# Batch 1's row transposes moved into later down projections, high activations written by ScalarE, own tiles for the second norm's constants

### Which function is being tuned?

```python
def ref(x, adj, ...):                     # x: 16 x 512 x 384, adj: 16 x 512 x 512, 8 heads of 48
    q, k, v = split_heads(x @ wq + bq), split_heads(x @ wk + bk), split_heads(x @ wv + bv)
    attn = softmax(q @ k.T * 48 ** -0.5 + adj)
    h = rmsnorm(x + (attn @ v) @ wo + bo, alpha1, gamma1)      # alpha * x * rsqrt(mean(x * x) + 1e-6) + gamma
    ff = silu(h @ w1 + b1) @ w2 + b2                           # 384 -> 1536 -> 384
    y = rmsnorm(h + ff, alpha2, gamma2)
    return layernorm(x + y)                                    # eps 1e-5
```

### What was edited?

Five things are done. `alpha2` and `gamma2` get tiles of their own, and are loaded four steps into the feed-forward part instead of when the first norm of batch 1 is done. The transposes of chunk `c` are issued in the middle of down projection `c + 1` of batch 0 instead of behind down projection `c`. ScalarE and VectorE handle the transposed chunk of a tile before that tile's sum instead of behind its square or sum. For batch 1 ScalarE applies silu twice to each block, first into the high part (fp32r) and then into the float32 buffer, and VectorE's cast is left out. GpSimd adds `gamma2` to the residual rows of batch 0 tile by tile, not to all four tiles ahead of the first norm.

```diff
--- before.py
+++ after.py
@@ -139,6 +139,7 @@
         ctx_rows = sb("ctx_rows", [P, QT, D])
         ctxT = sb("ctxT", [P, DC, 2, N], F32R)
         bias_b, alpha_b, gamma_b = sb("bias_b", [P, D]), sb("alpha_b", [P, D]), sb("gamma_b", [P, D])
+        alpha2_b, gamma2_b = sb("alpha2_b", [P, D]), sb("gamma2_b", [P, D])
         neg_max = sb("neg_max", [P, 2, QT, HALF + 1])
         bqs, bks, b1c = sb("bqs", [P, PAIRS]), sb("bks", [P, PAIRS]), sb("b1c", [P, FC])
         sq_sum, mean_sq, rstd = sb("sq_sum", [P, QT]), sb("mean_sq", [P, QT]), sb("rstd", [P, QT])
@@ -363,6 +364,9 @@
                     if s == STEP_OF[last] + 1:
                         sp.wait_ge(scores_read, 2 * (AT_UNIT[last] + 1))
                         load_adj_k(1, i)
+                if s == FF_FIRST + 4:
+                    for dst, src in ((alpha2_b, alpha2), (gamma2_b, gamma2)):
+                        sp.dma_start(dst[:], src.rearrange("(o n) -> o n", o=1).broadcast_to([P, D])).then_inc(ff_consts_loaded, 16)
                 if s == FF_FIRST + 10:
                     sp.wait_ge(res_biased, QT * B)
                     sp.dma_start(bias_b[:], b2.rearrange("(o n) -> o n", o=1).broadcast_to([P, D])).then_inc(b2_loaded, 16)
@@ -371,9 +375,6 @@
             sp.wait_ge(res_ready, QT * B)
             sp.wait_ge(res_biased, QT * B)
             sp.dma_start(x_res[:], rows(x, 0)).then_inc(ff_x_loaded, 16)
-            wait_h(sp, B - 1, QT - 1)
-            for dst, src in ((alpha_b, alpha2), (gamma_b, gamma2)):
-                sp.dma_start(dst[:], src.rearrange("(o n) -> o n", o=1).broadcast_to([P, D])).then_inc(ff_consts_loaded, 16)
             for b in range(B):
                 for tt in range(QT):
                     if b == 1 and tt == 0:
@@ -466,14 +467,14 @@
             for tt in range(QT):
                 rms(1, tt)
 
-            def finish_x(b):
+            def finish_x(b, tt):
                 pool.wait_ge(ff_x_loaded, 16 * (b + 1))
-                for tt in range(QT):
-                    pool.tensor_tensor(x_res[:, tt, :], x_res[:, tt, :], gamma_b[:], ALU.add).then_inc(x_biased, 1)
+                pool.tensor_tensor(x_res[:, tt, :], x_res[:, tt, :], gamma2_b[:], ALU.add).then_inc(x_biased, 1)
 
             pool.wait_ge(ff_consts_loaded, 32)
             for b in range(B):
-                finish_x(b)
+                for tt in range(QT if b == B - 1 else 1):
+                    finish_x(b, tt)
 
                 for n in range(QT * b, QT * (b + 1) if b < B - 1 else QT * b):
                     tt = n % QT
@@ -481,6 +482,8 @@
                     pool.tensor_scalar(mean_sq[:, tt:tt + 1], sq_sum[:, tt:tt + 1], RMS_EPS, 1.0, ALU.add, ALU.mult).then_inc(ff_mean_ready, 1)
                     pool.wait_ge(ff_mean_ready, n + 1)
                     pool.tensor_tensor(rstd[:, tt:tt + 1], mean_sq[:, tt:tt + 1], minus_half[:], ALU.pow).then_inc(ff_rstd_ready, 1)
+                    if tt + 1 < QT:
+                        finish_x(b, tt + 1)
                     pool.wait_ge(mv_ready, n + 1)
                     pool.tensor_scalar(var_eps[:, tt:tt + 1], mean_var[:, tt, 1:2], LN_EPS, 1.0, ALU.add, ALU.mult).then_inc(var_ready, 1)
                     pool.wait_ge(var_ready, n + 1)
@@ -575,6 +578,10 @@
                 act.wait_ge(up_done, FC * b + f + 1)
                 if b or f >= 2:
                     act.wait_ge(act_lo, FC * b + f - 1)
+                if b == B - 1:
+                    if f == 0:
+                        act.wait_ge(down_done, QT * b)
+                    act.activation(acth[:, f, :], up_ps[f % 3][:], ACT.Silu, bias=b1c[:, f:f + 1]).then_inc(act_hi, 1)
                 act.activation(act_f[:, f % 2, :], up_ps[f % 3][:], ACT.Silu, bias=b1c[:, f:f + 1]).then_inc(silu_done, 1)
 
             for s in range(FIRST, FF_FIRST):
@@ -597,6 +604,8 @@
                     act.activation(warm_up[:], eps[:, 0:1], ACT.Sqrt)
                 for tt in range(QT):
                     n = QT * b + tt
+                    if b == 0 and tt < DC:
+                        transposed(1, tt, hT_ps[tt % 2])
                     act.wait_ge(sum_ready, n + 1)
                     act.activation(down_ps[n % len(down_ps)][:, 0:D], h_rows[:, b, tt, :], ACT.Square, scale=D ** -0.5,
                                    accum_out=sq_sum[:, tt:tt + 1]).then_inc(ff_squared, 1)
@@ -605,8 +614,6 @@
                         act.activation(mean_sq[:, tt:tt + 1], sq_sum[:, tt:tt + 1], ACT.Sqrt, bias=eps[:, 0:1]).then_inc(root_ready, 1)
                         act.wait_ge(mv_ready, n + 1)
                         act.activation(var_eps[:, tt:tt + 1], mean_var[:, tt, 1:2], ACT.Sqrt, bias=eps[:, 1:2]).then_inc(root_ready, 1)
-                    if b == 0 and tt < DC:
-                        transposed(1, tt, hT_ps[tt % 2])
 
         @block.vector
         def _(dve):
@@ -711,14 +718,15 @@
                 dve.wait_ge(silu_done, FC * b + f + 1)
                 if b and f == 0:
                     dve.wait_ge(down_done, QT * b)
-                dve.tensor_copy(acth[:, f, :], act_f[:, f % 2, :]).then_inc(act_hi, 1)
+                if b < B - 1:
+                    dve.tensor_copy(acth[:, f, :], act_f[:, f % 2, :]).then_inc(act_hi, 1)
                 dve.wait_ge(act_hi, FC * b + f + 1)
                 dve.tensor_tensor(actl[:, f, :], act_f[:, f % 2, :], acth[:, f, :].bitcast(F32), ALU.subtract).then_inc(act_lo, 1)
 
             def finish(b, tt):
                 n, row, weighted = QT * b + tt, h_rows[:, b, tt, :], ctx_raw[:, tt % 2, 0:D]
                 dve.wait_ge(sum_ready, n + 1)
-                dve.tensor_tensor(weighted, row, alpha_b[:], ALU.mult).then_inc(ff_scaled, 1)
+                dve.tensor_tensor(weighted, row, alpha2_b[:], ALU.mult).then_inc(ff_scaled, 1)
                 if b == B - 1:
 
                     dve.wait_ge(root_ready, 2 * tt + 1)
@@ -930,6 +938,10 @@
 
                         pe.wait_ge(squared, QT + n)
                     for f in range(FC):
+                        if b == 0 and tt and f == FC // 2:
+                            if tt - 1 >= 2:
+                                pe.wait_ge(hT_lo, DC + tt - 2)
+                            transpose_h(1, tt - 1, hT_ps[(tt - 1) % 2])
                         if b == 0 and tt == 0 and f % W2_ROWS == 0:
                             pe.wait_ge(*w_split(W1_PIECES + f // W2_ROWS))
                         if tt == 0:
@@ -938,10 +950,6 @@
                             last = pe.matmul(down_ps[n % len(down_ps)][:, 0:D], a[:, f, cols], w[:, f, :], start=(f == 0 and k == 0),
                                              stop=(f == FC - 1 and k == 2))
                     last.then_inc(down_done, 1)
-                    if b == 0 and tt < DC:
-                        if tt >= 2:
-                            pe.wait_ge(hT_lo, DC + tt - 1)
-                        transpose_h(1, tt, hT_ps[tt % 2])
 
 
 # ---- launch: eight cores, each with its own batches; the weights repeated ----
```

### What does the profiler show before the change?

How to read it: one execution, slowest core, us unless ns; L and a number is a source line. 1 busy time by engine, 2 the same in 40 slices (tenths; PEclk the granted TensorE clock), 3 DMA queues, 4 the chain that set the end, 5 groups by cost and what they waited for, 6 DMA issues and landing times. The chain is left out here.

```text
span 276.9 us, 3641 instructions; the slowest of 8 cores (271.0 to 276.9 us)
## 1 busy us (share of the span) xinstructions
PE 257.1 (93%) x1304; PEld 187.2 (68%) x1304; DVE 195.1 (70%) x392; ACT 119.1 (43%) x217; POOL 78.1 (28%) x98
## 2 busy tenths in 40 slices
PE   6869999999999999999989999997899988999990
PEld 5646755555555565565625778897899867899990
DVE  4459777776978678887988399797145679744444
ACT  3352466455454546457587753523011213341111
POOL 3001257010100103520853291076072276100000
PEclk9799999999999999999999999999799997999998
DMA  6799104012113103031224043500500112000010
GB/s 151 192 228 279 54 0 115 2 39 76 40 38 77 38 2 78 8 116 57 57 58 161 11 116 116 142 0 8 165 0 28 57 44 102 0 2 0 32 53 28
DMA packets 13857, 19.17 MB, mean 69 GB/s; under 512 B 1824, under 2 KB 10528, under 8 KB 13840
## 3 DMA queue, kind: packets, MB, share of 16 engines
q1 hardware_dynamic: 13216, 16.78, 21.6%
q0 software_dynamic: 624, 2.17, 2.8%
HBM read 17.38 MB, written 1.57 MB: 68 GB/s over the span
## 5 line engine op out<-in xcount | busy, mean ns | idle before, releaser
L675 DVE CUSTOM_DVE_ANT_0 score_ps<-score_ps,adj_q 128x512 f32<-128x512 f32 x64 | 43.1, 714 | 23.3 <-PE score_ps L861 23.2
L685 DVE TENSOR_TENSOR probs<-score_ps,adj_k 128x512 f32<-128x512 f32 x64 | 41.1, 683 | 1.2 <-PE score_ps L861 1.2
L562 ACT ACTIVATE probs<-probs 128x512 f32<-128x512 f32 x64 | 37.3, 624 | 9.8 <-DVE probs L685 9.7
L875 PE MATMUL ctx_ps<-probs,values 128*64 128x512 f32 x128 | 34.5, 617 | 1.4 <-ACT ctx_raw L567 0.8
L405 POOL TENSOR_TENSOR values<-values,gamma_b 128x384 f32<-128x384 f32 x8 | 8.2, 1022 | 80.1 <-ACT values L536 59.6
L716 DVE TENSOR_TENSOR actl<-act_f,acth 128x512 fp32r<-128x512 f32 x24 | 21.6, 901 | 0.8
L714 DVE CAST acth<-act_f 128x512 fp32r<-128x512 f32 x24 | 16.7, 694 | 7.4 <-ACT act_f L578 7.4
L861 PEld LDWEIGHTS score_ps<-k_hi,q_hi 49*128 49x128 f32 x64 | 6.0, 183 | 22.4 <-DVE probs L685 15.0
L938 PE MATMUL fill_ps<-w2h,acth 128*128 128x384 f32 x60 | 20.8, 347 | 0.0
L938 PE MATMUL fill_ps<-w2h,actl 128*128 128x384 f32 x60 | 20.8, 347 | 0.0
L938 PE MATMUL fill_ps<-w2l,acth 128*128 128x384 f32 x60 | 20.7, 346 | 0.0
(11 more groups left out here) (156 smaller groups left out, 578.0 us busy)
## 6 DMA issues: line engine op xcount, KB each, us to landing
raw_ff<-in_L_gnn_w_dram SPq DMA_DIRECT2D x12, 384.0 KB, 3.5
adj_q<-in_adj_dram SPq DMA_DIRECT2D x8, 256.0 KB, 5.0
adj_k<-in_adjT_dram SPq DMA_DIRECT2D x8, 256.0 KB, 7.9
x_in<-in_xT_dram SPq DMA_DIRECT2D x6, 256.0 KB, 9.5
x_res<-in_x_dram POOLq DMA_DIRECT2D x2, 768.0 KB, 6.1
x_res<-in_x_dram SPq DMA_DIRECT2D x2, 768.0 KB, 5.4
out_dram<-h_rows SPq DMA_DIRECT2D x8, 192.0 KB, 1.9
x_res<-in_L_gnn_wv_dram SPq DMA_DIRECT2D x1, 576.0 KB, 9.2
```

The costliest lines, as they stand in the source:

```text
L562: act.activation(probs[:, slot, h, :], probs[:, slot, h, :], ACT.Exp).then_inc(exp_done, 1)
L675: dve.tensor_tensor_reduce(out=score_ps[u % 2][h][:], in0=score_ps[u % 2][h][:], in1=adj_q[:, i, :], scale=-1.0, scalar=BIG, op0=ALU.add, ...
L685: dve.tensor_tensor(probs[:, x_no % PROB_SLOTS, h, :], score_ps[u % 2][h][:], adj_k[:, i, :], ALU.add)\
L875: last = pe.matmul(ctx_ps[HALF * h:HALF * (h + 1), :], values[:, b, kc, 2 * pair + h, :], probs[:, x_no % PROB_SLOTS, h, :], start=(kc == ...
```

### How long did it take before?

| | before |
|---|---|
| time, median of 3 runs | 280.16 us (279.49 to 280.17) |
| the profiled execution's own time | 278.7 us |
| its span on the slowest core (core 7) | 276.9 us |
| spans of all cores | 271.0 to 276.9 us |
| busy on core 7: TensorE, VectorE, ScalarE, GpSimd | 257.1, 195.1, 119.1, 78.1 us |
| first up projection of batch 1 starts | 216.83 us |

### What was expected?

The prediction took TensorE to bound the kernel, with one gap ahead of each of two busy stretches; 2.8 us (first gap) + 1.4 us (clock dip) + 1.0 us (second gap) = 5.2 us saved gave 275.0 us, range 272.5 to 277.6 us.

### Did it help?

Change in run time: -1.2%.

| | before | after |
|---|---|---|
| time, median of 21 runs each | 280.02 us | 277.65 us |
| ratio, with its 95% interval | | 0.9876 (0.9847 to 0.9906) |
| profiled execution's own time | 278.7 us | 278.88 us |
| its slowest core (core 7) | 276.9 us | 277.1 us |
| median of its cores, die 0 and die 1 | 273.7, 275.3 us | 270.3, 271.6 us |

The kernel became faster: 0.9876 x 280.02 = 276.6 us, 3.5 us less. The ratio compares undisturbed executions only, so it is not that of the two medians. The execution that was profiled is one of the changed kernel's longer ones (278.88 us, where most runs lie between 274.3 and 278.2 us), and its length comes from one core: cores 0 to 6 took 268.9 to 273.0 us, core 7 took 277.1.

The account below looks back on a forecast made before the run.

Parts of the forecast that it names:

- The first gap of 2.8 us goes: Before batch 1's first row transposes: moved into the next down projection, they come at 195.3 us, ending TensorE's 2.8 us wait.
- the way to the other side: Constant loads among weight pieces delay h of batch 1 by 3 us; second gap 6 us, clock dips: 281 us; slower 0.04.
- Most of the dip of 1.4 us goes: Granted clock 0.87 behind the first gap, TensorE busy 11 us from 197 to 208: most of 0.13 x 11 = 1.4 us goes.
- the sum: Feed-forward part: 2.8 us first gap, 1.4 us clock dip and 1.0 us second gap, 5.2 us in all, all on the path.
- Each tile takes about 5 us, and some 0.9 us of the second gap stay: VectorE on batch 0 starts near 198, ends near 221 us; sixth up projection's silu near 223.8; 0.9 of 1.92 us stay.
- the 1.0 us in the sum: At the sixth up projection of batch 1: the second gap's share of the gain, with some 0.9 of 1.92 us staying.
- VectorE's cast counts at this one gap: Up projections of batch 1, sixth one's wait: VectorE has only actl left per block, without the 1.24 us cast.

### Why the time fell, and where the prediction was off

**The main cause.** TensorE stood still less in the feed-forward part, where it waited ahead of the first row transposes of batch 1 (the first gap) and ahead of the sixth up projection of batch 1 (the second gap): on a usual core its waits there fell from 2.84 + 1.54 + 0.84 + 0.28 = 5.5 us to 1.74 us, and the median core from 274.95 to 270.8 us on one chip. Two limits had held it, one behind the other. First, the transposes of batch 1 waited for h, the normed rows of batch 1; later, the up projections of batch 1 waited for VectorE, which could not start on batch 0 before the constants of the second norm had landed (a wait of 5.1 us with the transposes moved alone) and then waited 2.8 us more in its first tile, behind GpSimd's four gamma additions, where the changed kernel has 1.0 us. Each of the two parts of the change alone mostly moves the wait and does not end it. With the transposes moved alone the kernel took 277.87 us against 278.82 (ratio 0.9974, interval 0.9940 to 1.0007): the first gap is gone, and a typical core waits 1.1 + 2.9 us later. With everything but the moved transposes it took 277.78 us (0.9975, 0.9938 to 1.0012): the second gap is gone, and the first is 2.9 to 4.0 us on seven cores and 7.1 us on one. With both it takes 0.9876 of the time. The median core gained 0.9 us with the transposes moved alone, 1.7 us with everything but them, and 4.15 us with both (the last on another chip). What the early constants and the spread gamma additions give each was not measured.

**"The first gap of 2.8 us goes": right on most cores, wrong on the slowest one of the profile.** The prediction took this gap from core 7; on the other cores it had been 0.8 to 2.7 us. Behind the change it was 0 to 0.8 us on seven cores. On core 7 it was 4.1 us, because the broadcast loads of alpha2 and gamma2, issued between the weight pieces, held up the fifth piece of w2; ScalarE's copy of it as the high part, its split, came 8.9 us behind that of the fourth, against 2.7 us before. The prediction named this as the way to the other side, and took it for unlikely; in this execution it comes on every core to some degree (3.8 to 5.2 us on the other seven, 2.5 to 3.5 before), in a second one on most (2.9 to 5.4 us), and it is large on few. With the two loads issued behind the last piece the split was at 2.5 to 3.4 us on seven of eight cores, and no core had a first gap; with six loads at the early place it was at 11.4 to 19.9 us and the kernel took 283 us and more. What the two early loads cost is small and not settled: the two kernels ran on two chips, and against the kernel before on its chip the median core gained 4.15 us with them and 4.6 us without, 0.45 us apart; in the kernel's time the ratios 0.9878 and 0.9855 have intervals that overlap. None of 48 cores took over 274 us without them and 4 of 48 with them, but at least two of these four were late by a low clock at their start and not by a piece.

**"Most of the dip of 1.4 us goes": this dip was not there on a usual core, and another one went that the sum had left out.** The prediction took the dip of the slowest core behind the first gap, a granted clock of 0.87 between 197 and 208 us, for all; only core 1 had one too (0.92), and six cores had 1.00. Core 0 had a clock of 1.00 from 185 to 236 us before and after, behind gaps of 1.5 and 2.8 us. And on core 7 the gap of 4.1 us brought a deeper dip, 0.51 from 197 to 204 us and 0.69 from 197 to 208 us, so that there this term had the wrong sign. Behind the second gap the prediction had read a dip as well, and put nothing for it into the sum. Four of the eight cores had it, with 0.94 from 208 to 236 us, which is some 0.06 x 28 = 1.7 us by estimate; in the changed kernel all eight have 1.00. With VectorE's cast put back, and a second gap of 2.65 us, seven of the eight have 0.94 or 0.88 again. So the shorter second gap gives more than its own length.

**"Each tile takes about 5 us, and some 0.9 us of the second gap stay": the size was off.** The gap was 1.92 us on the slowest core and is 1.72 to 1.74 us on every core now, where some 0.9 us had been predicted; on a usual core it fell from 2.84 us, by 1.1 us, close to the 1.0 us in the sum. VectorE's third and fourth tile take 5.7 and 5.6 us: the gamma additions of GpSimd, which now run tile by tile beside VectorE, stretch one operation of the third tile from 0.62 to 1.38 us, and the additions of b2 the last operation of the fourth from 0.48 to 1.16 us. The prediction had counted the bare operations, though the fourth tile took 5.6 us before the change too, with its last operation at 1.17 us. An earlier start of VectorE cannot help any more: it takes the third transposed chunk ahead of the third tile's sum, and waits for it. The Trainium skill's SBUF — State Buffer, Who interferes with whom, says that a VectorE instruction with two inputs in SBUF contends with a GpSimd instruction that reads SBUF; the 1.38 us beside a gamma addition and 0.62 us without one agree with it. That VectorE's cast counts at this one gap was right: with the cast back the gap was 2.65 us, 0.9 us more, and no later block waited.

**What the sum left out.** Four of the eight cores had further waits of 0.7 to 1.2 us in the first up projections of batch 1, for the last transposed chunk and for a silu. The slowest core had none, and the prediction read that core alone. They went as well, since the chunk is now transposed half a down projection before it is needed and handled ahead of the sum.

**The sum.** Of the predicted 2.8 + 1.4 + 1.0 = 5.2 us, 3.5 us came in the kernel's time; the median core gained 4 us. The time is that of the slowest of eight cores, and which core that is changes: before, it was one with a long first gap and two dips of the clock; after, it is one with a late piece, which the change itself brings, or one whose clock was low at the start (0.67 and 0.71 between 10 and 30 us on a core of 274.9 us, where others took 268.2 to 268.8 us), on which the change does not bear. So the 276.6 us measured lie above the 275.0 us predicted, within its range. That they lie so near is in part luck: the sum was read from one core, counted a dip that most cores did not have, and left out the waits and the other dip that went.

### What carries over to other kernels?

Where an engine waits twice, look behind the first wait for who sets the second: here either part of the change alone gave 0.3%, which its interval does not tell from nothing, and both together 1.2%. A tile of its own for a constant lets its load be early, but the load should not be put between transfers that are themselves waited for; here there was room for it behind the last of them. Read the gaps on every core before a gain is summed: the slowest core's are not those of a usual one, and what leaves the slowest core leaves another in its place.

### What did the runs show of the hardware?

- A broadcast load of 192 KB to 128 partitions costs more than its size: it landed 4.3 us after its issue between weight pieces on core 0 of the changed kernel and 6.8 and 8.2 us after it on core 7, 2.9 and 3.3 us where it was issued behind the last piece, and 6.4 to 9.5 us as one of six on one core (4.6 to 16.2 us on another), while a piece of twice the size landed in 3.2 to 4.2 us in the median on the cores of the kernel before and of the changed one. Four more such loads moved the split of the piece behind them from 2.9 to 5.4 us behind the fourth to 11.4 to 19.9 us.
- A gap of TensorE does not by itself lower the clock: behind 1.5 and 2.8 us core 0 kept 1.00, behind 2.83 us core 7 showed 0.80 from 197 to 204 us, and behind 4.10 us it showed 0.51. Behind second gaps of 1.72 to 1.74 us the clock from 208 to 236 us was below 1.00 on 1 of 24 cores (the changed kernel twice, and with the late loads), behind gaps of 2.63 to 2.66 us on 7 of 8.
- VectorE's subtraction of 128x512 took 0.69 us, and 1.25 to 1.4 us while GpSimd added to tiles in SBUF.
